# A batch loop with four moved pieces of work, and idle transposes on TensorE behind the last batch

## The chip, the cores and the metric

The kernel runs on one core of one Trainium2 chip. The metric is the device time of one execution in microseconds, the median of three runs. Beside it stands one execution that the hardware profiler recorded; all rows below come from that one. TensorE's clock is granted at one of two levels, 1.2 and 2.4 GHz; the profile's column PEclk gives the granted share of 2.4 GHz.

## The reference, cut to what matters

128 batches of 32 tokens, 256 wide, go through three residual blocks:

```python
x = x + xattn(layernorm(x), ctx)       # 16 heads of 16, 257 context rows per batch, relative bias
x = x + attn(layernorm(x))             # keys, exp, a running sum along the 32 tokens, values
x = x + ffn(layernorm(x))              # top 2 of 8 experts, w2(silu(w1 x) * w3 x)
```

Everything is float32. The changed lines lie in the first two blocks, in the preparation of the expert weights, and in the hand-over to the experts.

## The kernel before

**Stages.** The first stage (`attention_programs`) runs over the 128 batches and then drains; the second (`expert_programs`) runs 71 tiles of 128 tokens through the experts. Each engine has a program of its own, written out by hand as a loop over `n` in `range(STEPS)`, with semaphores between the engines; an engine takes its instructions strictly in that order. Steps 0 to 127 are the batches, steps 128 to 159 only finish what the last batches started.

**A batch.** At step n TensorE does `scores(n)`, `weigh(n-1)`, `keys_of(n+1)`, then `pieces(n)`, `values_of(n+1)` and `turn(n)`. Each float32 operand is split into a high and a low part and multiplied three times (`exact3`, line 97). ScalarE makes the high part of a context (`high_ctx`), GpSimd the low part by a subtraction (`low_ctx`, line 408). GpSimd also spreads a batch's queries over the heads (`masked_q`, lines 418 to 425: five operations, the last of them writes `qbd_lo`); `scores(n)` waits for it. VectorE makes the low part of the keys (`low_k`, line 967), for which `scores` waits too. `keep_last` (line 432) is a small copy of GpSimd that `turn_stats` on TensorE (line 592) waits for at the end of a group.

**Groups.** Four tiles, 16 batches, form a group c; its later work is laid on steps by constants, `END[c] + K_...`, and `due(n, k)` says which group has a piece at step n. So the steps repeat with a period of 16. The last two groups have two tiles each (ends at batches 119 and 127), and the group before them ends at 111. `invert_weights` (line 1065) is a reciprocal on VectorE in four pieces at K_INV, K_INV + 1 (two of them) and K_INV + 2.

**Expert weights.** 96 units of 128x512 are loaded, split (ScalarE's `high_unit`, line 895, at step n; GpSimd's `low_unit`, line 476, at step n + 1) and stored again by the Sync queue, which then loads the unit after next. `units_at(n)` names the unit of a step:

```python
def units_at(n):
    return [3 * ((n - 1) // 4) + (n - 1) % 4] if 0 < n <= B and (n - 1) % 4 < 3 else []
```

so units lie on three steps of every four from step 1 to step 127.

**GpSimd's step.** Its order before is `keep_last(n - 1)`, `low_ctx(n + 2)`, `masked_q(n + 1)`, `low_unit`, then the pieces of groups: `join_last` (which waits for a transfer), `exp_keys`, `apply_values` (line 472), `scatter`.

**Sync queue.** Loads are issued in order. Ahead of the loop stand, among others, the rest of x (3072 KB, line 337), the first two units (line 349), the padding row (line 387), and in the loop the contexts from batch 6 on (line 315).

Of the kernel before, what the change touches and what calls it, by code (L numbers as in the profile page):

```python
# [26 lines left out]
B, T, D = 128, 32, 256  # L27
# [93 lines left out]
K_BACK, K_ST2, K_ROOT2, K_X3, K_X3T, K_LOGITS, K_CHOOSE, K_GATES = 17, 18, 19, 20, 21, 23, 24, 25  # L121
K_RANKS, K_PLACE, K_SCATTER = 26, 27, 28
STEPS = B + K_SCATTER + GT
Q_STATS, Q_NORM, Q_TURN, Q_MM0, Q_MM1 = 10, 12, 3, 4, 8


def due(n, k):

    return [c for c in range(NG) if END[c] + k == n]
# [5 lines left out]
    return [q] if (n - (k - 1)) % GB == 0 and ahead < q < QN else []  # L135


def units_at(n):

    return [3 * ((n - 1) // 4) + (n - 1) % 4] if 0 < n <= B and (n - 1) % 4 < 3 else []  # L140


def load_whole(pool, d, m, e):
# [10 lines left out]
def attention_programs(nc, d, m, ctx, sems):  # L154


    if True:
# [245 lines left out]
        def gpsimd(pool):  # L403
# [87 lines left out]
            pool.wait_ge(s_klk, 1)  # L491
            masked_q(0)
            for n in range(STEPS):
                if 0 < n <= B:
                    keep_last(n - 1)
                if n + 2 < B:
                    low_ctx(n + 2)
                if n + 1 < B:
                    masked_q(n + 1)
                for w in units_at(n - 1):  # L500
                    low_unit(w)
                if n == 0:
                    q_root(1)
                for q in q_due(n, Q_STATS, 1):
                    q_root(q)
                for c in due(n, K_ROOT1):
                    scale_offset(c, 0)
                for c in due(n, K_ROOT2):
                    scale_offset(c, 1)
                for c in due(n, K_LAST):  # L510
                    join_last(c)
                for c in due(n, K_SCALE):
                    scale_attention(c)
                for c in due(n, K_EXK):
                    exp_keys(c)
                for c in due(n, K_R):
                    apply_values(c)
                for i in range(GT):
                    for c in due(n, K_SCATTER + i):
                        if i < SIZES[c]:  # L520
                            scatter(c, i)
                if n == B + K_SCALE:
                    pool.wait_ge(s_attn, B)
                    pool.wait_ge(s_rinv, B)
                    for stored in s_ust:
                        pool.wait_ge(stored, 16 * UNITS)
                    load_whole(pool, d, m, 0)

        def tensor(pe):
# [33 lines left out]
            def turn(n):  # L563
                for c in range(SC):
                    after(pe, s_ptk[c], n)
                    if c == 0:
                        after(pe, s_own, n)
                    for g in range(GROUPS):
                        if c == 0:
                            pe.wait_ge(s_exp, GROUPS * n + g + 1)  # L570
                        mm = pe.transpose(ppt[c][:, P * g:P * (g + 1)], pr[:, n % 2, g, P * c:P * (c + 1)], ident)  # L571
                    mm.then_inc(s_ptmm[c], 1)
# [109 lines left out]
            def pieces(n):  # L682
# [26 lines left out]
                for half in range(CH):  # L709
                    for c in due(n, K_KATT + half):  # L710
                        key_attention(c, half, banks(c, n))
                    for c in due(n, K_VALS + half):
                        project_values(c, half, banks(c, n))

            def wait_pieces_read(n):

                for c in due(n, K_STAT):
                    pe.wait_ge(s_stk, c + 1)
                for c in due(n, K_BACK):
                    pe.wait_ge(s_x2, pairs(c + 1))  # L720
                for q in q_due(n, Q_TURN, 0):
                    pe.wait_ge(s_qxk, CH * (q + 1))
                for q in q_due(n, Q_MM0, 0):
                    pe.wait_ge(s_qk, CH * q + 1)
                for q in q_due(n, Q_MM1, 0):
                    pe.wait_ge(s_qk, CH * q + 2)
                for c in due(n, K_X3T):
                    pe.wait_ge(s_x3T, CH * (c + 1))
                for b in range(GT // 2):
                    for c in due(n, K_WO + b):  # L730
                        if 2 * b < SIZES[c]:
                            pe.wait_ge(s_x1, pairs(c) + b + 1)
                for c in due(n, K_LOGITS):
                    pe.wait_ge(s_lg, c + 1)
                for c in due(n, K_ZT):
                    pe.wait_ge(s_hT, CH * (c + 1))
                for c in due(n, K_KEYS):
                    pe.wait_ge(s_keys, CH * (c + 1))
                for c in due(n, K_RANKS):
                    pe.wait_ge(s_rkp, c + 1)  # L740
                for half in range(CH):
                    for c in due(n, K_KATT + half):
                        pe.wait_ge(s_ex, CH * c + half + 1)
                    for c in due(n, K_VALS + half):
                        pe.wait_ge(s_vals, CH * c + half + 1)
# [24 lines left out]
            for n in range(STEPS):  # L770
                if n < B:
                    if n:
                        wait_pieces_read(n - 1)
                    scores(n)
                if 0 < n <= B:
                    weigh(n - 1)
                if n + 1 < B:
                    keys_of(n + 1)
                if n == K_STAT + END[0]:
                    pe.wait_ge(s_pool, 80)  # L780
                    pe.wait_ge(m["s_wo"], 16 * HPG * GROUPS)
                pieces(n)
                if n + 1 < B:
                    values_of(n + 1)
                if n < B:
                    turn(n)

        def scalar(act):
            def high_ctx(n):
# [172 lines left out]
        def vector(dve):  # L962
# [232 lines left out]
            for n in range(STEPS):  # L1195
                if n < B:
                    biased(n)
                if 0 < n <= B:
                    own_heads(n - 1)
                if n == 0:  # L1200
                    q_stats(1)
                if n == 1:
                    q_norm(1)
                for q in q_due(n, Q_STATS, 1):
                    q_stats(q)
                for q in q_due(n, Q_NORM, 1):
                    q_norm(q)
                for c in due(n, K_ST1):
                    dve.wait_ge(s_x1, pairs(c) + 1)
                    tile_stats(c, 0, range(2), lambda i: xtile(c, i), SIZES[c] == 2)  # L1210
                for c in due(n, K_ST1 + 1):
                    if SIZES[c] > 2:
                        dve.wait_ge(s_x1, pairs(c + 1))
                        tile_stats(c, 0, range(2, SIZES[c]), lambda i: xtile(c, i), True)
                    finish_stats(c, 0, SIZES[c], 1.0 + LN_EPS, LN_EPS * LN_EPS)
                for c in due(n, K_ST2):
                    dve.wait_ge(s_x2, pairs(c + 1))
                    tile_stats(c, 1, range(SIZES[c]), lambda i: xtile(c, i), True)
                for c in due(n, K_ST2 + 1):
                    finish_stats(c, 1, SIZES[c], 1.0, LN_EPS)  # L1220
                for half in range(CH):
                    for c in due(n, K_SUM + half):
                        sum_weights(c, half)
                for c in due(n, K_INV):
                    invert_weights(c, 0, 1, False)
                for c in due(n, K_INV + 1):
                    invert_weights(c, 1, 2, True)
                    invert_weights(c, 2, 3, False)
                for c in due(n, K_INV + 2):
                    invert_weights(c, 3, 4, True)  # L1230
                for half in range(CH):
                    for c in due(n, K_KW + half):
                        pool_keys(c, half)
                for c in due(n, K_CHOOSE):
                    choose(c)
                for c in due(n, K_GATES):
                    gates(c)
                for c in due(n, K_PLACE):
                    place(c)
                if n + 1 < B:  # L1240
                    low_k(n + 1)
                if n < B:
                    invert_sums(n)
                for c in due(n, K_BACK):
                    add_pooled(c, banks(c, n))
                for q in q_due(n, Q_TURN, 0):
                    low_qx(q)
                for b in range(GT // 2):
                    for c in due(n, K_WO + b):
                        if 2 * b < SIZES[c]:  # L1250
                            add_attention(c, b, banks(c, n))
                for c in due(n, K_LOGITS):
                    keep_logits(c, banks(c, n))
                for c in due(n, K_RANKS):
                    keep_ranks(c, banks(c, n))
                if n < B:
                    keep_prT(n)
# [486 lines left out]
```

## Time and profile before

| | |
|---|---|
| median of 3 runs | 1794.69 us (1793.33 to 1798.70) |
| profiled execution, its own time | 1794.71 us |
| its span, first to last instruction | 1793.0 us |
| mean granted clock of TensorE over the span | 0.965 |

The profiled execution lies within 0.02 us of the median, so a difference worked out on its trace can be taken from the median as it stands. Time outside the span is 1.7 us.

In a timeline row the columns are start, duration, engine, line, operation, output and inputs, shapes, count, and in brackets the idle time just before and what ended it. Lines are those of the kernel before.

### The profile page before, as it was taken

To read this page: it belongs to the slowest core of one execution; us is meant where nothing else is said; L and a number is where in the kernel's file an instruction comes from. 1 tells how busy PE (TensorE), PEld (TensorE's weight loads), DVE (VectorE), ACT (ScalarE), POOL (GpSimd) and SP (SyncE) were. 2 spreads that over 40 slices of the span, in tenths; PEclk is the share of its full clock that TensorE was granted. 3 is DMA by queue.
4 is the path that set the end of the run, shared out by engine and by line. 5 is a ranking of instruction groups with operands and counts; after the bars stand their busy time and mean duration, and the time that the engine had idled before them with its cause. 6 is when DMAs were issued, how large, how long until landed. Compare 5 with 4: busy or idle time off the path is not lost.

```text
span 1793.0 us, 44576 instructions
## 1 busy us (share of the span) xinstructions
PE 1651.3 (92%) x12685; PEld 1452.9 (81%) x12686; DVE 1079.2 (60%) x3093; ACT 898.0 (50%) x2199; POOL 967.0 (54%) x1570
## 2 busy tenths in 40 slices
PE   6799999989999999999899755999999999999997
PEld 5689878878788788788787644888888888888886
DVE  4476687886887877967867665443433433334443
ACT  3577767767677667677666421222222222222222
POOL 3578678697797796886977642222222222222222
PEclk8899999999999999999999867999999999999999
DMA  4545345444354353453453345133334252433110
GB/s 136 172 148 156 113 119 144 124 140 142 117 156 125 107 167 107 131 156 109 144 140 108 102 186 198 42 118 105 101 118 145 78 179 80 139 109 112 37 42 11
DMA packets 129250, 217.93 MB, mean 122 GB/s; under 512 B 19352, under 2 KB 82382, under 8 KB 125008
## 3 DMA queue, kind: packets, MB, share of 16 engines
q1 hardware_dynamic: 114032, 139.77, 26.5%
q0 software_dynamic: 14496, 75.81, 12.1%
q8 instruction: 74, 1.21, 0.3%
q10 hardware_dynamic: 576, 0.54, 0.1%
q14 instruction: 72, 0.59, 0.1%
HBM read 664.24 MB, written 74.28 MB: 412 GB/s over the span
## 4 chain that ended last, share of the span: by engine, by line
PE 51%; POOL 22%; issue 12%; DMA 6%; DVE 5%; SPq 2%; POOLq 0%; ACT 0%; DVEq 0%; ACTq 0%
PE p L97 19%; PE py L97 10%; POOL ctxT_lo L408 5%; PE pk L97 4%; PE pv L97 3%; PE phT L1412 3%; POOL qbd_hi L418 3%; POOL qbd_f L418 3%; PE ppt L582 3%; POOL unit_lo L476 3%; POOL qbd_lo L425 2%; POOL xs_scratch L483 2%; PE psc L557 2%; PE ppt L571 2%; PE psc L599 2%
## 5 line engine op out<-in xcount | busy, mean ns | idle before, releaser
L97 PE MATMUL p<-wbuf,xT_hi 128*128 x1136 | 367.2, 404 | 1.0 <-DVE xT_lo L1580 1.0
L807 ACT ACTIVATE pr<-scores_biased,nmax 128x257 f32<-128x257 f32 x512 | 254.7, 500 | 120.5 <-DVE nmax L989 120.5
L408 POOL TENSOR_TENSOR ctxT_lo<-ctxT_all,ctxT_hi 128x512 fp32r<-128x512 f32 x128 | 165.9, 1296 | 191.9 <-ACT ctxT_hi L792 191.6
L97 PEld LDWEIGHTS p<-wbuf,xT_hi 128*128 128x128 f32 x1136 | 204.9, 190 | 39.3 <-issue 1.4
L1373 POOL DMA_INDIRECT ysb<-out_x,owner x71 | 72.9, 1026 | 294.8 <-issue 187.8
L97 PE MATMUL p<-wbuf,xT_lo 128*128 x568 | 223.6, 394 | 0.0
L1597 DVE TENSOR_TENSOR h<-g,p 128x512 f32<-128x512 f32 x142 | 97.7, 688 | 201.7 <-PE p L97 200.3
L989 DVE CUSTOM_DVE_ANT_0 scores_biased<-psc,negbias_all 128x257 f32<-128x257 f32 x512 | 188.2, 423 | 48.9 <-PE psc L557 29.4
L97 PE MATMUL py<-wbuf,hT_hi 128*128 x1136 | 211.9, 285 | 6.0 <-DVE hT_lo L1584 6.0
L97 PEld LDWEIGHTS py<-wbuf,hT_hi 128*128 128x128 f32 x1136 | 187.3, 192 | 18.7 <-issue 8.1
L1378 POOL DMA_INDIRECT out_x<-ysb,owner x71 | 72.6, 1023 | 220.6 <-DVE ysb L1590 219.7
L1483 ACT CAST hT_hi<-phT 128x512 fp32r<-128x512 f32 x142 | 83.3, 587 | 212.0 <-PE phT L1412 205.1
L1584 DVE TENSOR_TENSOR hT_lo<-phT,hT_hi 128x512 fp32r<-128x512 f32 x142 | 98.0, 690 | 131.6 <-ACT hT_hi L1483 131.6
L97 PE MATMUL pv<-wv_hi,ctxT_hi 128*128 128x256 f32 x512 | 161.5, 315 | 5.7 <-DVE nmax L989 5.7
L97 PE MATMUL py<-wbuf,hT_lo 128*128 x568 | 162.0, 285 | 0.0
L557 PE MATMUL psc<-kT,qbd_hi 64*128 64x258 f32 x1024 | 112.5, 307 | 52.0 <-DVE kT L967 29.4
L97 PE MATMUL pk<-ctxT_hi,wk_hi 128*128 128x256 f32 x512 | 159.7, 312 | 0.0
L582 PE MATMUL ppt<-prT,v_all 128*64 128x128 f32 x2048 | 145.9, 287 | 13.8 <-ACT prT L813 12.8
L1003 DVE COPY prT<-ppt 128x512 f32<-128x512 f32 x128 | 87.7, 685 | 110.3 <-PE ppt L571 109.0
L97 PE MATMUL pk<-ctxT_lo,wk_hi 128*128 128x256 f32 x512 | 145.6, 284 | 0.0
L97 PE MATMUL pk<-ctxT_hi,wk_lo 128*128 128x256 f32 x512 | 145.5, 284 | 0.0
L97 PE MATMUL pv<-wv_lo,ctxT_hi 128*128 128x256 f32 x512 | 144.5, 282 | 0.0
(244 smaller groups left out, 4200.0 us busy)
## 6 DMA issues: line engine op xcount, KB each, us to landing
wbuf<-split_weights POOLq DMA_DIRECT2D x71, 6144.0 KB
wbuf<-split_weights POOLq DMA_DIRECT2D x79, 1536.0 KB
ctxT_all<-in_ctxT SPq DMA_DIRECT2D x128, 256.0 KB, 2.8
unit_raw<-in_w SPq DMA_DIRECT2D x96, 256.0 KB, 3.1
split_weights<-unit_hi SPq DMA_DIRECT2D x96, 256.0 KB
split_weights<-unit_lo SPq DMA_DIRECT2D x96, 256.0 KB
xt<-xs_scratch SPq DMA_DIRECT2D x71, 132.5 KB, 2.4
stat_spread<-stat_scratch SPq DMA_DIRECT2D x56, 128.0 KB, 4.8
```

What stands on the lines that cost most here:

```text
L97: mm = pe.matmul(out, stationary[a], moving[b], start=(first and i == 0), stop=(last and i == len(EXACT) - 1))
L408: pool.tensor_tensor(ctxT[1][:, n % 2], raw[:, n % RING], ctxT[0][:, n % 2].bitcast(F32), ALU.subtract).then_inc(s_cl, 1)
L418: pool.tensor_tensor(out[:, half], qT[:, n // GB % 2, half, n % GB * T:(n % GB + 1) * T].unsqueeze(1).broadcast_to([P, HPG, T]), m["const" ...
L557: mm = pe.matmul(psc[g][:, 0:SP2], qbd[a][r:r + GD, n % 2, g // 2, :, :].rearrange("p h t -> p (h t)"), kT[b][r:r + GD, n % 2, g // 2, :], ...
L582: mm = pe.matmul(ppv[GD * side:GD * (side + 1), P * pair:P * (pair + 1)], v[:, n % 2, c, GD * g:GD * (g + 1)], prT[:, c, g, :], start=(c = ...
L807: act.activation(pr[:, n % 2, g, :], sc[:, g, :], ACT.Exp, bias=nmax[:, n % 2, g:g + 1], scale=-1.0, accum_out=rsum[:, n % 2, g:g + 1]).th ...
L989: dve.tensor_tensor_reduce(out=sc[:, g, :], in0=psc[g][:, 0:S], in1=negbias[:, g, :], scale=1.0, scalar=3.0e38, op0=ALU.add, op1=ALU.min, ...
L1003: dve.tensor_copy(prT[:, 1, :, :].rearrange("p g q -> p (g q)"), ppt[1][:]).then_inc(s_ptk[1], 1)
L1373: pool.indirect_dma_start(ysb[:, u, :], None, d["out"], bass.IndirectOffsetOnAxis(owner[:, u, :], 0), bounds_check=TOKENS - 1, oob_is_err= ...
L1483: act.copy(hT[0][:, hf, :], phT[hf][:]).then_inc(s_hTh, 1)
L1584: dve.tensor_tensor(hT[1][:, hf, :], phT[hf][:], hT[0][:, hf, :].bitcast(F32), ALU.subtract).then_inc(s_hTk, 1)
L1597: dve.tensor_tensor(h[:, hf, :], g[:, hf, :], p3[hf][:], ALU.mult).then_inc(s_gated, 1)
```

## The change

Four moves and one addition:

- The units start at step 8 and lie on every step whose remainder by 16 isn't 10, 11 or 12, as a list of 96 steps up to 127.
- GpSimd does `masked_q(n + 1)` as the first thing of step n, ahead of `keep_last` and `low_ctx`.
- Of the two reciprocals of step K_INV + 1 one goes behind `low_k` and `invert_sums` of that step.
- From step 131 to step 149, but not at 134 and 137, TensorE turns the identity four times behind the pieces of the step, into columns 384 to 511 of a bank whose columns there nobody reads, and 32 times when the last ranks have been read. Three waits on TensorE keep these writes behind reads of the same bank.

```diff
+U_FIRST = 8
...
+UNIT_STEPS = [n for n in range(U_FIRST, B + 1) if (n + 1 - END[0]) % 16 not in (12, 13, 14)][:UNITS]
+
 def units_at(n):
-    return [3 * ((n - 1) // 4) + (n - 1) % 4] if 0 < n <= B and (n - 1) % 4 < 3 else []
+    return [UNIT_STEPS.index(n)] if n in UNIT_STEPS else []
...
             for n in range(STEPS):
+                if n + 1 < B:
+                    masked_q(n + 1)
                 if 0 < n <= B:
                     keep_last(n - 1)
                 if n + 2 < B:
                     low_ctx(n + 2)
-                if n + 1 < B:
-                    masked_q(n + 1)
                 for w in units_at(n - 1):
                     low_unit(w)
...
+            def stay_busy(out, count):
+                for i in range(count):
+                    pe.transpose(out[:, 384:512], ident, ident)
...
                 pieces(n)
+                if n == B + 3:
+                    pe.wait_ge(s_stk, NG)
+                if n == END[NG - 3] + K_LOGITS + 1:
+                    pe.wait_ge(s_lg, NG - 2)
+                if n == END[NG - 3] + K_RANKS + 1:
+                    pe.wait_ge(s_rkp, NG - 2)
+                if B + 3 <= n < END[NG - 1] + K_LOGITS and n not in (END[NG - 3] + K_LOGITS, END[NG - 3] + K_RANKS):
+                    stay_busy(psc[3], 4)
                 if n + 1 < B:
                     values_of(n + 1)
                 if n < B:
                     turn(n)
+            pe.wait_ge(s_rkp, NG)
+            stay_busy(psc[3], 32)
...
                 for c in due(n, K_INV + 1):
                     invert_weights(c, 1, 2, True)
-                    invert_weights(c, 2, 3, False)
...
                 if n < B:
                     invert_sums(n)
+                for c in due(n, K_INV + 1):
+                    invert_weights(c, 2, 3, False)
```

## Rows read from the trace of the kernel before

**Rows 1.** The page's first part: busy time, share of the span, instructions
```profile
PE 1651.3 (92%) x12685; PEld 1452.9 (81%) x12686; DVE 1079.2 (60%) x3093; ACT 898.0 (50%) x2199; POOL 967.0 (54%) x1570
```

**Rows 2.** Timeline of TensorE, first batches: start, us, operation, idle before and releaser
```profile
57.36 1.98 PE L582 MATMUL ppt<-prT,v_all 128*64 128x128 f32 x16 [12.75 <-ACT prT L813]
...
64.99 0.51 PE L557 MATMUL psc<-kT,qbd_hi 64*128 64x258 f32 x4
...
72.25 0.51 PE L557 MATMUL psc<-kT,qbd_hi 64*128 64x258 f32 x4
```

**Rows 3.** Timeline of ScalarE, same stretch
```profile
55.72 0.62 ACT L895 CAST unit_hi<-unit_raw 128x512 fp32r<-128x512 f32 x1 [13.84 <-DMA unit_raw<-in_w]
```

**Rows 4.** Timeline of the Sync queue, same stretch: issue times
```profile
41.63 0.44 SPq L337 DMA_DIRECT2D x_all<-in_x  x1
...
50.43 1.00 SPq L315 DMA_DIRECT2D ctxT_all<-in_ctxT  x2
```

**Rows 5.** Busy time by stretch, first batches; clock, DMA share, GB/s last
```profile
42.00:56.00 14.00, 2.53 (x26) 2.12 (x24) 3.62 (x14) 0.28 (x1) 0.00 (x0) 0.71 1.02 327
57.40:61.40 4.00, 4.00 (x26) 3.67 (x27) 1.03 (x2) 2.40 (x9) 3.49 (x8) 0.50 0.24 67
```

**Rows 6.** Waits of TensorE from 120 to 1000 us: total, times, longest
```profile
PE psc L557 <- DVE kT L967: 26.5, 21, 3.7
PE psc L557 <- POOL qbd_lo L425: 19.2, 14, 3.2
PE psc L592 <- POOL stat_all L432: 1.0, 3, 0.3
```

**Rows 7.** Timeline of all engines about the scores of batch 68
```profile
537.17 1.31 POOL L408 TENSOR_TENSOR ctxT_lo<-ctxT_all,ctxT_hi 128x512 fp32r<-128x512 f32 x1
...
540.82 0.51 PE L557 MATMUL psc<-kT,qbd_hi 64*128 64x258 f32 x4 [1.22 <-POOL qbd_lo L425]
...
542.76 0.39 PE L97 MATMUL pk<-ctxT_hi,wk_hi 128*128 128x256 f32 x1
```

**Rows 8.** Timeline of TensorE at the scores of batch 116
```profile
913.41 0.51 PE L557 MATMUL psc<-kT,qbd_hi 64*128 64x258 f32 x4 [3.22 <-POOL qbd_lo L425]
```

**Rows 9.** Timeline of all engines about the statistics' turn after batch 79
```profile
633.40 1.30 DVE L1075 TENSOR_TENSOR_SCAN cum<-consts,keys 128x512 f32<-128x512 f32 x1
...
636.92 2.40 POOL L472 TENSOR_TENSOR keys<-cum,vals 128x1024 f32<-128x1024 f32 x1
...
639.71 0.30 PE L592 MATMUL psc<-consts,stat_all 128*128 128x128 f32 x1 [0.34 <-POOL stat_all L432]
```

**Rows 10.** Timeline of all engines, batches 77 to 79
```profile
616.11 3.36 DVE L1065 RECIPROCAL cum<-cum 128x256 f32<-128x256 f32 x2
...
629.35 0.51 PE L557 MATMUL psc<-kT,qbd_hi 64*128 64x258 f32 x4 [3.17 <-DVE kT L967]
```

**Rows 11.** Busy time by stretch behind the last batch, columns as in Rows 5
```profile
1013.80:1017.20 3.40, 3.40 (x21) 2.96 (x17) 2.24 (x4) 0.29 (x2) 1.84 (x3) 0.51 0.04 7
1017.20:1027.40 10.20, 5.51 (x26) 3.65 (x24) 4.53 (x14) 4.73 (x10) 3.42 (x4) 1.00 0.51 158
1027.40:1034.20 6.80, 5.09 (x12) 3.82 (x12) 1.12 (x3) 1.07 (x2) 5.06 (x7) 0.50 0.40 123
1037.70:1047.90 10.20, 6.59 (x23) 5.38 (x22) 6.95 (x34) 3.25 (x7) 1.30 (x2) 0.50 1.02 410
1054.70:1079.90 25.20, 9.76 (x36) 8.18 (x36) 14.25 (x66) 3.77 (x10) 12.38 (x14) 0.50 0.19 65
```

**Rows 12.** Timeline of TensorE behind the last batch
```profile
1058.12 1.71 PE L652 MATMUL ppt<-gate_all,ex 128*128 128x8 f32 x8
...
1072.52 1.88 PE L652 MATMUL psc<-gate_all,ex 128*128 128x8 f32 x8 [0.46 <-ACT ex L886]
...
1093.28 0.69 PE L1393 MATMUL pxT<-consts,xt 128*128 128x128 f32 x2 [13.45 <-DMA xt<-xs_scratch]
```

**Rows 13.** Timeline of TensorE in a batch: eight transposes
```profile
524.60 1.04 PE L571 MATMUL ppt<-consts,pr 128*128 128x128 f32 x8
```

## The prediction

> **What bounds the kernel now.** I read the page's first part, then the granted clock and busy times by stretch, then the waits of TensorE, then the timelines where it waits. TensorE is busy for 1651 of 1793 us [rows 1]; the experts' 680 us at the end are almost without a gap and untouched. What can be won is TensorE's idle time before them, in three places. First, a stall in batch 2: TensorE stands still for 12.75 us because ScalarE does not deliver prT [rows 2], and ScalarE stands still for 13.84 us because its next instruction splits unit 0, whose load has not landed [rows 3]. Second, inside the batches: between 120 and 1000 us TensorE waits 47 us in all, 26.5 for VectorE's low keys, 19.2 for GpSimd's `qbd_lo`, 1.0 for the statistics [rows 6]. Third, the drain behind the last batch, where one group's chain passes from engine to engine and TensorE mostly runs at 1.2 GHz [rows 11].
>
> **Units from step 8 on.** The load of unit 0 is issued behind the rest of x, 3 MB, which goes out at 41.63 [rows 4]; the queue moves 327 GB/s at a DMA share of 1.02 from 42 to 56 us [rows 5], so it is full and nothing lands sooner. At step 1 ScalarE has to wait for it; at step 8 it doesn't. What goes with the stall is TensorE's 12.75 us of idle time and, since it then hadn't stood still, the level of 1.2 GHz in the 4.0 us behind it [rows 5]: half of 4.0 is 2.0. Sum 14.7. What is late next? ScalarE takes context 6 at step 4, and this load is issued at 50.43 [rows 4], behind unit 0. Behind the landing of unit 0 at 55.7 [rows 3] come unit 1 (256 KB), the padding row (132.5) and the context (256): 645 KB at 327 GB/s are 2.0 us, so it lands at about 57.7. The scores of batch 4 start at 72.25 [rows 2], so at 57.5 without the stall, and ScalarE comes to context 6 just then. A tie: at most a few tenths are lost here, and later contexts are issued earlier than now, since the Sync queue no longer waits for units to be stored between them. Bounds 13.1 (a loss of 1.5 at context 6) to 14.7. I take 14.7. The units are then denser (13 steps of 16, before 12): one subtraction of 1.3 us on GpSimd and one cast of 0.62 on ScalarE more per 16 steps, about 124 us. GpSimd is busy for 54% of the span [rows 1], and the three steps left free are those before its `exp_keys` and three scatters, where it runs without a pause. Cost nothing, covered by GpSimd's idle time; without this cover it would be 1.3 us for each of seven periods.
>
> **masked_q first.** In each of the steps GpSimd does a low context (1.25 us) and then the masked queries (five instructions, from 538.45 to 540.75, 2.3 us) [rows 7]. Where GpSimd comes late into a step, `scores` of the next step waits for the second. Two places carry the 19.2 us. At a remainder of 4, GpSimd has stood in `join_last` for a transfer: six waits of 0.3 to 1.6 like the one of 1.22 [rows 7], 6.1 together, and one of 3.22 [rows 8]. With the queries first they are ready 1.45 us sooner (1.25 and 0.2 for `keep_last`). They are ahead by more than the 1.22, and the transfer itself starts some 2 us sooner, as its issue stands behind the store of a unit that GpSimd now splits earlier; I take the whole 9.4. The rest, 9.8 us, lies at remainders 14 to 0, and there VectorE is close behind: at batch 79 the wait is for the low keys, 3.17 us [rows 10], and GpSimd's lateness only shifts it. Taken period by period down to those 3.2 to 3.5 us, 4.4 are won. What is moved back is `low_ctx` and `keep_last`. `low_ctx` then ends where `masked_q` ended, in the worst place at 540.75, and `keys_of` reads it only at 542.76 [rows 7]: 2.0 us of slack, no cost. `keep_last` is different. At the end of a group `turn_stats` waits for it. Before, `apply_values` starts at 636.92, the copy follows and the turn comes at 639.71 [rows 9]. Now `apply_values` can start when VectorE's sum ends, at 634.70 [rows 9], and ends at 637.1; then 2.3 of queries and 0.2 of copy, and the turn comes at 639.85 while TensorE, 0.5 sooner through its scores, is ready 0.6 earlier than it is let. Eight groups by 0.6 are 4.8 us lost. Bounds: 0, and 2.3 each, 18.4. Net 9.4 + 4.4 - 4.8 = 9.0; bounds for the net -5 to 19. Queued behind the moved operations on GpSimd are the unit and the group's pieces, in the same total.
>
> **The reciprocal behind low_k.** Both reciprocals, 3.36 us at 616.11, still stand ahead of the low keys of batch 79, where TensorE waits [rows 10]; only the low keys of batch 78 come 1.7 sooner, and nobody waits for them there. Between 0 and 2 us for the whole run (0.3 us at each group); I take 0.
>
> **Identity transposes.** Eight transposes take 1.04 us in a batch [rows 13], 0.11 each one behind the other; four are 0.44, and 0.87 at 1.2 GHz. 17 steps by four are 68. Most fall into idle time of TensorE, which from 1054.7 on is busy for 9.76 of 25.2 us [rows 11]. Not all: those of step 141 stand between the last `project_values` and the logits at 1058.12, which had no idle time ahead [rows 12], 0.87 at 1.2 GHz; those of 148 and 149, eight, stand ahead of the logits at 1072.52, which had 0.46 [rows 12]: 1.75 - 0.46 = 1.28; steps 133, 136 and 138 add about 0.7. If the clock changes nowhere, the drain is 2.9 longer. In return, TensorE works for 5.09, 6.59 and 9.76 us at half clock in three stretches [rows 11], 21.4 in all, nearly all on the chain; at 2.4 GHz it would be 10.7 shorter, less 1.3 for the transposes on the path, 9.4. What decides is whether four transposes per step hold the level. The clock rose at 1017.2 behind 3.40 us of unbroken work [rows 11], of which 13 of 21 instructions were float32 transposes, so they do count as work here. But the long stretch from 1054.7 has TensorE idle for 15 of 25 us [rows 11], and 12 to 17 transposes there fill a small part; the level of 1.2 may well stay. I take 2.5, between -2.9 and 9.4 a little below the middle. The 32 at the end, 7 us at half clock, run while the last scatters and loads do and cost nothing: TensorE stands still for 13.45 us before the experts' first turn [rows 12]; without this cover they would cost those 7.
>
> The Trainium skill, "TensorE: Matmul & The Clock Gate", section "Part 4: PE-mode transpose", speaks against this part: it says that the full clock does not engage for transpose-mode work, as that isn't counted as busy in the same way. By that rule the term of the drain would be the loss of 2.9 instead of the gain of 2.5. The row just named, a rise behind mostly transposes, disagrees with it.
>
> **Sum.** 1794.7 - 14.7 - 9.0 - 2.5 = 1768.5 us.
>
> **The rivals.** (a) The transposes do not hold the clock: 1794.7 - 23.7 + 2.9 = 1773.9. For it: TensorE's long pauses from 1054.7 on [rows 11]. Against: the rise at 1017.2. This is also what that rule of the skill would do here. (b) The clock is held throughout: 1794.7 - 23.7 - 9.4 = 1761.6. Against: the same pauses. (c) `turn_stats`, late behind `masked_q`, eats what the batches win (1.7 us in each of eight groups, when GpSimd's operations stretch): 1794.7 - 14.7 - 2.5 = 1777.5. (d) Slower than before: `low_ctx`, now last of the three, comes too late for `keys_of` in every step. Its slack is 2.0 us [rows 7]; each step in which GpSimd's 3.55 us stretch by more than that costs TensorE the excess. To lose the 26.2 us and 5.4 more over 120 steps, each would have to stretch by 2.26 us; no typical step of the trace shows that. It would give 1800 us.
>
> **How the numbers follow.** Forecast 46% (its own range 1762 to 1775), (a) 20%, (b) 12%, (c) 14%, (d) 3%, and 5% for what I don't see, more of it above. The range 1754 to 1782 takes in (a), (b) and (c) with two thirds of the bounds of the batches; some 2 in 10 stay outside, mostly ends of these bounds. A measurement of this kernel can tell about 0.3%, 5.4 us, from no change. All cases but (d) and part of the unseen win more than that, as 13 us of the stall are nearly sure: faster 0.95, same 0.03, slower 0.02.
>
> **What would show it.** At the start: no wait of ScalarE for a unit, scores of batch 3 at about 50.3 instead of 64.99. In the batches: waits for `qbd_lo` down from 19.2 to under 5, those for the low keys still near 26, those for the statistics up from 1.0 to about 5; the scores of the last batch then start about 24 us sooner. In the drain: some 2 us less from there to the experts' first turn, the clock at 2.4 GHz in more of the stretches before 1060 and still 1.2 after. Wrong would be: a new wait of `keys_of` for `low_ctx`, a wait for the statistics of 2 us per group, or a drain that is longer.

## The result and the profile after

The changed kernel takes 1785.19 us (median of nine, 1777.84 to 1793.81) where the kernel before, on the same chip, takes 1796.4: a ratio of 0.993, interval 0.9912 to 0.9949. It is faster, by about 11 us or 0.7%, but 16.7 us slower than forecast, and outside the range of 1754 to 1782.

The page's first part of the kernel after (busy time, share, instructions; answers to [rows 1]):
```profile
span 1783.5 us, 44777 instructions
PE 1663.8 (93%) x12785; PEld 1464.9 (82%) x12786; DVE 1053.1 (59%) x3093; ACT 898.2 (50%) x2199; POOL 959.5 (54%) x1570
```
The hundred instructions more on TensorE are the transposes; its total says nothing yet about where the time went. For that the span is cut at three instructions that every kernel here has: the first scores of batch 3, those of batch 127, and the experts' first turn of x. In us, from the timelines:

| kernel | start | batches | drain | experts | span |
|---|---|---|---|---|---|
| before | 65.0 | 941.0 | 87.3 | 699.7 | 1793.0 |
| after | 51.3 | 949.4 | 84.8 | 698.0 | 1783.5 |
| difference | -13.7 | +8.4 | -2.5 | -1.7 | -9.5 |
| forecast | -14.7 | -9.0 | -2.5 | 0 | -26.2 |

The whole miss lies in the batches: they should have become 9 us shorter, and became 8 longer. Waits of TensorE there (the same stretch and columns as [rows 6]):
```profile
PE ppt L586 <- ACT prT L831: 26.7, 9, 5.1
PE psc L561 <- DVE kT L985: 20.8, 26, 2.3
PE psc L596 <- POOL stat_all L436: 3.2, 5, 0.7
PE psc L561 <- POOL qbd_lo L429: 0.7, 1, 0.7
```
The last three rows are as hoped: the wait for GpSimd's queries has gone from 19.2 to 0.7 us, and the turn of the statistics costs a little. (Which part of the change took the queries' wait away, these rows don't tell; x2_old_units and x4_units_only below do.) The first row is new: `weigh` stands nine times for prT, the turned attention weights, which ScalarE copies. That wait didn't exist in [rows 6]. What ScalarE itself waits for, in the same stretch:
```profile
ACT unit_hi L913 <- DMA unit_raw<-in_w: 36.0, 11, 6.1
```
In the kernel before, this wait comes to 1.4 us in the whole stretch. It is the stall of [rows 3] again, no longer once at the start but smaller and in nearly every group: ScalarE stands before the split of a unit whose load hasn't landed, and the copies of v and prT stand behind it. One of them, on three engines. TensorE, then ScalarE, then the Sync queue (issue time, duration of the issue):
```profile
521.47 0.28 PE L561 MATMUL psc<-kT,qbd_lo 64*128 64x258 f32 x2
525.67 1.55 PE L586 MATMUL ppt<-prT,v_all 128*64 128x128 f32 x12 [3.92 <-ACT prT L831]
```
```profile
518.22 1.08 ACT L838 CAST qxT_hi<-psc 128x512 fp32r<-128x512 f32 x2
524.03 0.62 ACT L913 CAST unit_hi<-unit_raw 128x512 fp32r<-128x512 f32 x1 [4.74 <-DMA unit_raw<-in_w]
524.56 0.58 ACT L820 COPY v_all<-pv 128x512 f32<-128x512 f32 x1
525.03 0.59 ACT L831 COPY prT<-ppt 128x512 f32<-128x512 f32 x1
```
```profile
509.52 0.46 SPq L353 DMA_DIRECT2D unit_raw<-in_w  x1
...
511.16 3.69 SPq L385 DMA_DIRECT2D stat_spread<-stat_scratch  x8
515.20 0.40 SPq L364 DMA_DIRECT2D out_x<-x_all  x1
515.64 0.49 SPq L360 DMA_DIRECT2D split_weights<-unit_hi  x1
516.19 0.95 SPq L360 DMA_DIRECT2D split_weights<-unit_lo  x1
517.18 1.07 SPq L353 DMA_DIRECT2D unit_raw<-in_w  x1
```
The late load is the one of 517.18. It is issued behind a group's eight spreading DMAs (128 KB each) and the store of its x (512 KB), which come once in 16 steps, and behind the two stores of a unit (256 KB each); its data are wanted one step later. The stretches of this place, with the clock, the DMA share and GB/s last:
```profile
517.00:524.10 7.10, 4.75 (x46) 4.38 (x44) 5.03 (x20) 2.20 (x7) 6.04 (x6) 0.99 1.06 348
```
Until the load has landed the DMA engines are full, and it takes 6.85 us from issue to use, where the median unit load of this run lands 3.4 us after its issue. The Trainium skill, "DMA: Bandwidth & Descriptors", section "Queues, rings and completion order", says that on each DMA engine the descriptors of one issuing queue are consumed in ring order. These rows are in line with it, and so is x5_load_first below, which changes only the order of issue. The kernel before has the same eight DMAs in the same place of its queue, but not the load behind them:
```profile
521.99 0.44 SPq L349 DMA_DIRECT2D unit_raw<-in_w  x1
522.48 0.45 SPq L315 DMA_DIRECT2D ctxT_all<-in_ctxT  x1
523.04 3.69 SPq L381 DMA_DIRECT2D stat_spread<-stat_scratch  x8
526.77 0.43 SPq L360 DMA_DIRECT2D out_x<-x_all  x1
...
532.17 0.45 SPq L349 DMA_DIRECT2D unit_raw<-in_w  x1
```
Counting steps from 0 in each period of 16, the DMAs of the group go out in the Sync queue's step 1, and there the queue also stores the unit of step 0 and loads the unit two places on. The old list has no unit at step 0 (it leaves out every fourth step), so nothing is loaded there. The new list has units at 0, 1 and 2, and the load for step 2 stands behind the group's DMAs.

A long stall also costs what follows it. Within this one the clock falls, and TensorE runs at 1.2 GHz for 6.83 us:
```profile
520.40:523.84 3.44, 1.35 (x17) 0.98 (x14) 2.16 (x9) 0.00 (x0) 3.36 (x2) 1.00 1.06 384
523.84:530.67 6.83, 5.00 (x29) 4.64 (x30) 1.05 (x2) 5.19 (x15) 6.83 (x11) 0.51 0.35 113
530.67:537.00 6.33, 6.33 (x60) 5.56 (x59) 3.29 (x13) 5.45 (x13) 4.76 (x10) 0.99 0.30 86
```

### The profile page after: what moved, and what is told of

Read it like the earlier page. It is cut to its first block, busy times and chain, and to the rows that moved or that the text cites. A ratio compares the mean times of both kernels' runs of the same rounds, so it can differ in the third digit from the quotient of the medians.

```text
span 1783.5 us, 44777 instructions
## 1 busy us (share of the span) xinstructions
PE 1663.8 (93%) x12785; PEld 1464.9 (82%) x12786; DVE 1053.1 (59%) x3093; ACT 898.2 (50%) x2199; POOL 959.5 (54%) x1570
## 4 chain that ended last, share of the span: by engine, by line
PE 43%; POOL 20%; issue 9%; DMA 7%; DVE 3%; SPq 3%; ACT 1%; POOLq 0%; DVEq 0%; ACTq 0%
PE p L97 19%; PE py L97 10%; POOL ctxT_lo L412 4%; PE phT L1431 3%; POOL xs_scratch L487 3%; POOL unit_lo L480 3%; POOL qbd_hi L422 3%; POOL qbd_f L422 3%; DMA unit_raw<-in_w 2%; PE pk L97 2%; POOL qbd_lo L429 2%; DMA out_x<-ysb,owner 2%; DMA ysb<-out_x,owner 2%; PE pv L97 2%; PE ppt L586 1%
## 5 line engine op out<-in xcount | busy, mean ns | idle before, releaser
L825 ACT ACTIVATE pr<-scores_biased,nmax 128x257 f32<-128x257 f32 x512 | 254.8, 500 | 98.1 <-DVE nmax L1007 85.5
L586 PE MATMUL ppt<-prT,v_all 128*64 128x128 f32 x2048 | 145.7, 286 | 27.8 <-ACT prT L831 26.7
L586 PEld LDWEIGHTS ppt<-prT,v_all 128*64 128x64 f32 x2048 | 113.6, 140 | 46.4 <-ACT prT L831 28.8
```

What stands on the lines that cost most here:

```text
L586: mm = pe.matmul(ppv[GD * side:GD * (side + 1), P * pair:P * (pair + 1)], v[:, n % 2, c, GD * g:GD * (g + 1)], prT[:, c, g, :], start=(c = ...
L825: act.activation(pr[:, n % 2, g, :], sc[:, g, :], ACT.Exp, bias=nmax[:, n % 2, g:g + 1], scale=-1.0, accum_out=rsum[:, n % 2, g:g + 1]).th ...
```

## The experiments

Two things were open: which part of the change lengthens the batches, and whether the transposes earn the drain's 2.5 us. All ratios are to the kernel before, run beside each kernel. The table of all, in us (time is the median; batches, drain and the wait for prT, from 60 to 1010 us, come from the one profiled execution):

| kernel | time | ratio, interval | batches | drain | wait for prT |
|---|---|---|---|---|---|
| after | 1785.19 | 0.993 (0.9912 to 0.9949) | 949.4 | 84.8 | 26.7 |
| x1_skip2 | 1748.58 | 0.9729 (0.9708 to 0.975) | 916.9 | 84.6 | 4.5 |
| x2_old_units | 1771.92 | 0.9851 (0.9828 to 0.9874) | 924.9 | 85.8 | 0 |
| x3_no_turns | 1785.64 | 0.9937 (0.992 to 0.9953) | 952.4 | 85.6 | 28.4 |
| x4_units_only | 1800.64 | 1.0032 (1.0017 to 1.0047) | 960.8 | 85.5 | 27.5 |
| x5_load_first | 1767.06 | 0.9827 (0.9808 to 0.9846) | 935.3 | 87.3 | 1.1 |
| x6_skip2_no_turns | 1753.7 | 0.9754 (0.9733 to 0.9774) | 915.5 | 86.3 | 2.7 |
| x7_skip2_recip_back | 1753.05 | 0.976 (0.9739 to 0.9781) | 915.6 | 86.7 | 3.2 |
| x8_skip2_queries_back | 1775.42 | 0.9875 (0.9857 to 0.9893) | 940.4 | 87.0 | 3.1 |
| x9_skip6 | 1783.12 | 0.9918 (0.9886 to 0.995) | 952.5 | 84.1 | 30.5 |
| x10_skip2_again | 1751.58 | 0.9743 (0.9717 to 0.977) | 915.2 | 86.6 | 2.1 |
| x11_skip2_no_turns_again | 1749.36 | 0.9736 (0.9707 to 0.9765) | 916.2 | 85.7 | 1.3 |
| x12_turns_12 | 1750.66 | 0.9736 (0.9704 to 0.9767) | 916.8 | 83.9 | 4.5 |

**x1_skip2.** Everything of the change, but step 2 of each period has no unit; the first unit comes at step 4, so that all fit.
```diff
-U_FIRST = 8
+U_FIRST = 4
-UNIT_STEPS = [n for n in range(U_FIRST, B + 1) if (n + 1 - END[0]) % 16 not in (12, 13, 14)][:UNITS]
+UNIT_STEPS = [n for n in range(U_FIRST, B) if n < 16 or n % 16 not in (2, 10, 11, 12)][:UNITS]
```


> The changed kernel with another list of units: none at a remainder of 2, the steps won back at 4 to 7 and, in the first 16 steps, at 10 to 12. Theory: the 26.7 us that TensorE waits for prT in the changed kernel come from ScalarE waiting for a unit's load at the remainder of 2, since this load is issued behind the spread of the statistics; without a unit there the wait falls under 3 us and the time to about 1785 - 25 = 1760 us. Rival: masked_q ahead of the other work makes GpSimd late for ScalarE (it waits 12.6 us for the copy of keep_last there); then the wait stays and the time is 1785 us.

Measured 1748.58, lower than the 1760 expected. Waits of TensorE from 60 to 1010 us:
```profile
PE psc L561 <- DVE kT L985: 24.0, 29, 2.3
PE ppt L586 <- ACT prT L831: 4.5, 4, 1.6
...
PE psc L561 <- POOL qbd_lo L429: 2.6, 2, 1.9
```
The waits for prT go from 26.7 to 4.5, and the batches are 32.5 us shorter. A load still goes out behind the group's DMAs, but the unit after next is now that of step 3, not of step 2:
```profile
498.43 3.69 SPq L385 DMA_DIRECT2D stat_spread<-stat_scratch  x8
...
504.13 0.59 SPq L353 DMA_DIRECT2D unit_raw<-in_w  x1
```
ScalarE takes this one at 515.23, 11.1 us after its issue, and doesn't wait. The busy time of TensorE in the batches, of the kernel after and of this one, shows that only 21 of the 32.5 us are idle time:
```profile
51.20:1000.60 949.40, 895.01 (x8142) 784.78 (x8140) 696.27 (x2162) 660.80 (x1745) 736.52 (x1197) 0.98 0.44 133
```
```profile
50.60:967.50 916.90, 883.49 (x8144) 774.58 (x8144) 696.13 (x2162) 660.39 (x1745) 737.80 (x1199) 1.00 0.46 138
```
949.40 - 895.01 is 54.4 us of idle time, 916.90 - 883.49 is 33.4. The other 11.5 are the same matmuls, shorter: seven stretches at 1.2 GHz, 34 us in all, lie in the batches of the kernel after, and one of 3.4 in those of this one. Six of the seven begin within the six longest waits for prT, of 3.2 to 5.1 us, or up to 1.1 us behind them; the seventh follows a wait of 2.29 us for the low keys.

**x2_old_units and x4_units_only.** The change without the new list (the edit below), and the new list alone, put into the kernel before.
```diff
 def units_at(n):
-    return [UNIT_STEPS.index(n)] if n in UNIT_STEPS else []
+    return [3 * ((n - 1) // 4) + (n - 1) % 4] if 0 < n <= B and (n - 1) % 4 < 3 else []
```


> The changed kernel with the units of the kernel before (three steps of four from step 1); masked_q first, the moved reciprocal and the transposes stay. Theory: the stall of 13.8 us at the start comes back and the 26.7 us for prT go: 1785 + 14 - 27 = 1772 us. Rival (masked_q first is at fault): the waits for prT stay, 1799 us.

> The kernel before with the new list of units alone. Theory: the stall at the start goes (-14), the waits for prT come (+27), and these hide the 9.4 us for which TensorE waited at the remainder of 4: 1795 - 14 + 27 - 9 = about 1799 us, no faster than before. Rival (the list is harmless, masked_q first is at fault): 1795 - 14 = 1781 us.

Measured 1771.92 and 1800.64. The list alone makes the batches 19.8 us longer (960.8 against 941.0), which eats the 14.2 that it wins at the start. It has the stall whole, and hardly a wait for the queries is left, though `masked_q` isn't moved here:
```profile
PE psc L561 <- DVE kT L971: 27.8, 20, 2.9
PE ppt L586 <- ACT prT L817: 27.5, 10, 5.6
PE psc L561 <- POOL qbd_lo L429: 0.5, 1, 0.5
```
All the rest makes them 16.1 shorter (924.9). The two together would be +3.7; the change has +8.4, so 4.7 us go to their working together. One reason stands in the waits for `qbd_lo`: from 19.2 us they fall to 3.8 with the rest alone and to 0.5 with the list alone, so both parts take away the same waits, and that can be won only once. How this comes to just 4.7 no run here shows, and 4.7 us between single profiles is little beside the 16 us over which nine runs of the kernel after are spread.

**x9_skip6.** As x1_skip2, but step 6 is free, not step 2: as many units in a period, as early a first one.
```diff
-UNIT_STEPS = [n for n in range(U_FIRST, B) if n < 16 or n % 16 not in (2, 10, 11, 12)][:UNITS]
+UNIT_STEPS = [n for n in range(U_FIRST, B) if n < 16 or n % 16 not in (6, 10, 11, 12)][:UNITS]
```


> As the list with step 2 free, but the free step is the sixth after a group's start instead of the second: as many units in a period (12 of 16), as early a first one (step 4). Theory (order on the Sync queue): the unit at the group's first step is there again, so the load of the unit at the second step is again issued behind the eight spreading DMAs; prT waits stay near 27 us and the time near 1783 (1776 to 1788). Rival (density: 13 units in 16 steps are too many for ScalarE and GpSimd): it is as fast as with step 2 free, 1745 to 1755, prT waits under 8.

Measured 1783.12, the time of the kernel after. Waits of TensorE and of ScalarE:
```profile
PE ppt L586 <- ACT prT L831: 30.5, 10, 5.9
...
ACT unit_hi L913 <- DMA unit_raw<-in_w: 39.5, 11, 6.9
```
So it isn't how dense the units are; it is the one unit whose load goes out behind the group's DMAs and is wanted one step later. This is the experiment that separates the two, as the first one changed both.

**x5_load_first.** The list of the change, but the Sync queue serves the units ahead of the group's spreading and its store.
```diff
-                for c in due(n, K_SPREAD):
-                    spread_stats(c)
-                for c in due(n, K_BACK + 1):
-                    store_x2(c)
                 for w in units_at(n - 1):
                     store_unit(w)
                     if w + 2 < UNITS:
                         load_unit(w + 2)
+                for c in due(n, K_SPREAD):
+                    spread_stats(c)
+                for c in due(n, K_BACK + 1):
+                    store_x2(c)
```


> The changed kernel, its list of units as it is, but the Sync queue stores and loads the units of a step ahead of the spread of the statistics and the store of x, which go behind them. Theory (the load comes late because it is issued behind the spread): the 26.7 us of waiting for prT fall under 5, and the time comes near that of the list without the remainder of 2, 1750 to 1757 us; join_last comes some 2 us later and may cost 1 us per group. Rival (a unit at the remainder of 2 is too much for ScalarE or GpSimd, wherever its load stands): 1785 us.

Measured 1767.06, between the theories. The wait for prT is gone, but two others come back (waits of TensorE, then of GpSimd):
```profile
PE psc L561 <- POOL qbd_lo L429: 13.8, 7, 6.1
PE psc L603 <- POOL stat_spread L451: 6.2, 5, 3.5
...
PE ppt L586 <- ACT prT L831: 1.1, 2, 0.6
```
```profile
POOL stat_spread L443 <- DMA stat_spread<-stat_scratch: 29.5, 8, 5.9
```
Now the spread is the late one (GpSimd's wait for it was 7.2 us in the kernel after and 16.0 in x1_skip2), and GpSimd, which stands for it in `join_last`, is late with the queries behind: the wait for `qbd_lo` is 13.8, against 2.6 in x1_skip2. A unit at step 2 is thus not too much for ScalarE by itself. The place behind the group's DMAs was what made the load late; putting something else there moves part of the stall. With step 2 free, what stands there isn't wanted soon.

**x8_skip2_queries_back and x7_skip2_recip_back.** x1_skip2 with `masked_q` behind the other two again, and with the reciprocal ahead of `low_k` again.
```diff
-                if n + 1 < B:
-                    masked_q(n + 1)
                 if 0 < n <= B:
                     keep_last(n - 1)
                 if n + 2 < B:
                     low_ctx(n + 2)
+                if n + 1 < B:
+                    masked_q(n + 1)
```
```diff
                     invert_weights(c, 1, 2, True)
+                    invert_weights(c, 2, 3, False)
...
-                for c in due(n, K_INV + 1):
-                    invert_weights(c, 2, 3, False)
```


> The list without the remainder of 2, and masked_q behind keep_last and low_ctx again, as before. Theory (masked_q first earns the waits for qbd_lo): 10 to 18 us of these waits come back, the 3.4 for the statistics go to 1, 1757 to 1765 us. Rival (the steps without units at 10 to 12 keep GpSimd in time by themselves): under 5 us of waits, 1750 to 1753 us.

> The list without the remainder of 2, and both reciprocals of one step ahead of the low keys again. Forecast of the prediction: the move is worth 0 to 2 us, so 1749 to 1751 us. Rival: the waits for the low keys at a remainder of 15 fell from 3.2 to 3.7 us in the kernel before to 1.74 to 2.3 in the changed one by this move; then they go up again by 1.4 in each of seven groups, 1759 us.

The queries' place is worth 1775.42 - 1748.58 = 26.8 us with this list, 23.5 of it in the batches; 1775.42 is slower than either theory had it. Without it, the waits are:
```profile
PE psc L561 <- DVE kT L985: 31.2, 21, 2.9
PE psc L561 <- POOL qbd_lo L429: 10.3, 8, 3.4
```
The wait for `qbd_lo` grows by 7.7 us and the one for the low keys by 7.2. Of the 23.5 us, 12.5 are idle time of TensorE (45.9 against 33.4), as some smaller waits get shorter; the other 10.9 are the same matmuls, longer (894.4 us against 883.5): seven stretches at 1.2 GHz, 30.7 us in all, lie in these batches, against one of 3.4 in x1_skip2. The reciprocal's place can't be told from nothing: 0.976 and x1_skip2's 0.9729, with overlapping intervals, and the batches are no longer (915.6 against 916.9).

**x3_no_turns, x6_skip2_no_turns, x10_skip2_again and x11_skip2_no_turns_again.** The change without the transposes and their waits; the same from x1_skip2; and x1_skip2 with and without them once more, in five rounds.
```diff
-                if n == B + 3:
-                    pe.wait_ge(s_stk, NG)
...
-                    stay_busy(psc[3], 4)
...
-            pe.wait_ge(s_rkp, NG)
-            stay_busy(psc[3], 32)
```


> The changed kernel without the transposes behind the last batch and their three waits. Theory: the drain, 84.8 us from the scores of the last batch to the experts' first turn, goes back to about 87.3, and the 1.5 us that the experts were shorter are lost too; time about 1785 + 4 = 1789 us. Rival: the transposes do not change the clock to speak of, and the shorter drain is a matter of where the batches ended: 84 to 85 us, time 1785.

> The list without the remainder of 2, and no transposes behind the last batch. If they are worth as little as in the changed kernel (1785.6 without them, 1785.2 with them): 1749 us, drain 85 to 86 instead of 84.6 us. Rival (they earn the 2.5 us that were forecast for them): 1752 us and a drain of 87.

> The list with step 2 free, unchanged, measured in five rounds beside the same kernel without its transposes. Both theories: 1746 to 1752.

> The list with step 2 free and no identity transposes nor their waits. Theory (the transposes earn nothing that can be measured): within 2.5 us of the same kernel with them. Rival (they earn what the first measurement seemed to show): 4 to 6 us slower, 1752 to 1757.

Without them 1785.64 against 1785.19, and 1749.36 against 1751.58: nothing. The 5 us of x6_skip2_no_turns over x1_skip2 didn't return in five rounds. Nor is a drain of 84.8 against 87.3 a result: one and the same kernel, x1_skip2 and x10_skip2_again, had 84.6 and 86.6 in its two profiles.

**x12_turns_12.** x1_skip2 with twelve transposes per step instead of four.
```diff
-                    stay_busy(psc[3], 4)
+                    stay_busy(psc[3], 12)
```


> The list with step 2 free and twelve transposes instead of four in each of the 17 steps behind the last batch; the 32 at the end stay. Theory (filling doesn't pay, TensorE's level isn't what the chain of the last group waits for): eight more transposes of 0.11 us in 17 steps are 15 us, of which a third or more falls on the chain, 1751 to 1757, drain 87 to 92 instead of 84.6. Rival (four were too few to hold the level): the stretch of 30 us at 1.2 GHz in the drain goes, TensorE's work in it is 5 us shorter, 1742 to 1746, drain 80.

Measured 1750.66, drain 83.9: each theory half right. Busy times and clock in the drain without transposes (x11_skip2_no_turns_again), then with four (x1_skip2), then with twelve:
```profile
1018.81:1053.40 34.59, 6.20 (x28) 5.40 (x27) 21.82 (x94) 3.03 (x8) 14.32 (x15) 0.50 0.30 94
```
```profile
1014.40:1045.12 30.72, 22.75 (x102) 20.95 (x101) 17.89 (x83) 2.78 (x8) 14.20 (x15) 0.50 0.24 83
```
```profile
968.50:1052.40 83.90, 59.58 (x430) 53.24 (x430) 53.56 (x193) 20.20 (x48) 36.52 (x41) 0.90 0.42 150
995.05:1036.01 40.96, 34.78 (x280) 32.48 (x278) 28.17 (x113) 9.69 (x22) 18.62 (x21) 1.00 0.50 194
```
Four transposes per step leave most of the long stretch at 1.2 GHz. Twelve hold 2.4 GHz from 995 to 1036 us, and the time is the same. TensorE's work in this stretch was 6.2 us at half clock without any transposes, so about 3 us were there to win; what the transposes on the path take of it, no run separates. What the chain mostly waits for isn't TensorE. Its rows at the end, with twelve and then in the kernel after:
```profile
1038.31 0.61 PE L666 MATMUL psc<-sel,consts 128*128 128x16 f32 x2 [4.39 <-DVE sel L1154]
...
1052.36 0.69 PE L1412 MATMUL pxT<-consts,xt 128*128 128x128 f32 x2 [7.50 <-DMA xt<-xs_scratch]
```
```profile
1070.30 0.61 PE L666 MATMUL psc<-sel,consts 128*128 128x16 f32 x2 [4.40 <-DVE sel L1154]
...
1071.62 6.26 PE L721 MATMUL psc<-consts 128*128 128x128 f32 x32 [0.28 <-DVE rank_parts L1159]
...
1085.48 0.69 PE L1412 MATMUL pxT<-consts,xt 128*128 128x128 f32 x2 [7.60 <-DMA xt<-xs_scratch]
```
TensorE waits 4.4 us for VectorE's selection and over 7 for the scattered rows. (These rows lie at 1.2 GHz in both kernels, so they don't show what a held clock does.) What it does shows up to there: from the last batch's scores to this row of `sel` it is 69.8 us with twelve transposes per step, where 2.4 GHz is held for 41 us on end, and 70.9 without any.

The best version is x1_skip2 (0.9743, interval 0.9717 to 0.977, in the five rounds), about 46 us below the kernel before; the same without the transposes is as fast.

## Why the prediction missed

**Units from step 8 on.** The start was right: 13.7 of 14.7 us, within its bounds of 13.1 to 14.7. The step that failed is the sentence that the denser units "Cost nothing, covered by GpSimd's idle time". The cost was sought in the two instructions that a unit puts on GpSimd and ScalarE, and the density isn't what costs: x9_skip6 has one unit fewer in a period and takes the same time. But a unit also issues three DMAs on the Sync queue, and one unit's load, wanted a step later, now came to stand behind the group's nine large ones. In place of 0, the list costs 19.8 us in the batches by itself (x4_units_only). The rows for it were in the trace of before: eight DMAs, 3.69 us of issue together, in every 16 steps, with a unit's load just ahead and the next one ten us later.

**masked_q first.** Right in its direction, too small in its size. That qbd_lo's waits in the kernel after are 0.7 us, under the 5 foretold, doesn't show it, as the list alone brings them to 0.5; x2_old_units does, where they fall from 19.2 to 3.8, and no `keys_of` of the batches waits for `low_ctx`. There the change but for the units takes 16.1 us off the batches where 9.0 were forecast. Part of the difference is the term of `turn_stats`: 4.8 us of loss were taken, and the waits for the statistics rose by 2.3. Another part is the step by which GpSimd's lateness "only shifts" the wait for the low keys, so that these stay near 26: from 60 to 1010 us they fall from 29.4 to 22.0 in x2_old_units, and x8_skip2_queries_back, with the queries late again, has 31.2 where x1_skip2 has 24.0. They are TensorE's largest wait in x1_skip2.

**The reciprocal.** Taken as 0, and 0 is what the runs can tell.

**Identity transposes.** The drain's sum came out as foretold, -2.5, by chance: without the transposes it is the same within what two profiles of one kernel differ. Of the two halves of that step, "they count as work here" held. In the kernel after, with the 32 transposes that start at 1071.62, the clock rises while TensorE does nothing else:
```profile
1069.97:1076.80 6.83, 6.22 (x29) 6.11 (x30) 5.22 (x21) 0.00 (x0) 2.45 (x3) 0.51 0.28 94
1076.80:1080.21 3.41, 1.08 (x9) 0.84 (x8) 3.07 (x12) 0.62 (x1) 1.76 (x2) 0.99 1.06 242
```
Without them, in x3_no_turns, it stays at 0.50 from 1070 to 1090 us, over the same place. The rule of the Trainium skill that the prediction weighed ("TensorE: Matmul & The Clock Gate", section "Part 4: PE-mode transpose": the full clock does not engage for transpose-mode work) disagrees with these rows and with the 41 us at 1.00 of x12_turns_12; here the measurement decides. The other half, that a held clock would shorten the chain by up to 9.4 us, failed: x12_turns_12 held most of it and gained nothing that can be measured. The 32 at the end were covered, as foretold: they take 6.26 us, and the wait for the scattered rows behind them is 7.6 us instead of 13.45.

**The sum.** Against the forecast of 1766.8 us for the span: +1.0 at the start, +17.4 in the batches (+19.8 for the units, -7.1 for masked_q and what goes with it, +4.7 together), 0 in the drain, -1.7 in the experts: +16.7. None of the rivals named this place; the nearest in time, (c) with 1777.5, lets the batches come out even, where they grew by 8.4, and has another cause.

## What to carry to other kernels

When work is moved to other steps, list every DMA that goes with it and write down what stands ahead of each on its queue in the new step: a transfer that is hidden in one step of a period can be late in the next one. If one place of the queue is crowded, leave it free of loads wanted soon; here, changing the order at that place won about half as much, as something else came late instead. And before filling idle time to hold a clock, read what the chain waits for: idle time that is ended by another engine or a DMA didn't end sooner here.

## What the runs showed of the hardware

A stall of TensorE costs more than its length: between the kernel after and x1_skip2, 21 us less idle time came with 11.5 us less time in the same matmuls, as six stalls of 3.2 to 5.1 us each came with 3.4 to 6.8 us at 1.2 GHz. Identity transposes count as work for the clock here: 32 in a row brought 2.4 GHz back, where without them it stayed at 1.2, and twelve per step held it for 41 us in x12_turns_12, in which the span won nothing.
